# Four graph layers on one core: another order on VectorE, the deep layers in one block, and kept rows in the last layer

## The chip, the core and the metric

The kernel runs on one core of a Trainium2 chip. The metric is the device time of one execution in microseconds (us); that of several executions is given as their median. TensorE (PE) multiplies matrices into PSUM, VectorE (DVE) and ScalarE (ACT) work element by element, GpSimd (POOL) issues the indirect transfers (gathers and scatters by a list of row numbers), and SyncE (SP) issues dense transfers. Each engine has its own queue of instructions and waits on semaphores for the others.

## The reference

3125 nodes with 256 features and 50000 edges `src` to `dst`, sorted by `dst`. Four layers follow one another, each as

```
x = layernorm(x + layer(x))
layer 0: three times  h = relu(layernorm(mlp((1 + eps) h + sum of h[src] by dst) + h))
layer 1: eight heads of 64:
    e = leaky_relu(s_src[src] + s_tgt[dst], 0.2);  alpha = softmax of e by dst
    out = elu(concat(sum of alpha * h[src] by dst) @ Wo + bo)
layer 2: h = x @ in_W + in_b
    three times  h = relu((h + sum of h[src] by dst) @ W1 + b1) @ W2 + b2
    out = concat(all h) @ out_W + out_b
layer 3: four heads of 64 on the same edges:
    feats = relu(x @ W1 + b1) @ W2 + b2
    e = leaky_relu(relu([feats[row], feats[col], elem] @ A1 + ab1) @ A2 + ab2, 0.2)
    w = exp(e - max e)
    out = (sum of w * feats[col] by row) / (sum of w by row)
```

In layer 3 `row` is `src` and `col` is `dst`, and `elem` is the edge's weight.

## The kernel before

Nodes are held in 25 tiles of 128; the deep layers go through them in five fifths (`NST`) of five tiles. Layers 0 and 2 sum over neighbours with a dense table of edge counts as the matrix; layers 1 and 3 go edge by edge. An edge list is cut into chunks of 128 edges, each of which belongs to one tile of target nodes. For a chunk GpSimd gathers 128 rows by an indirect transfer, VectorE builds a one-hot matrix of the targets ("same"), and TensorE adds the weighted rows to their targets by a product with it.

**Second layer, `gat_messages`.** 444 chunks in 74 groups of `GC1` = 6, with two buffers for everything. For a group VectorE turns targets into a one-hot (`onehot`), TensorE picks the target's score parts out of a table (`rows`), VectorE adds the three parts and makes the scores (`scores`), ScalarE takes the exponential and weights the second half of the heads with it, VectorE weights the first half (`messages`), TensorE multiplies by `same` (`merge`, two chunks into one accumulator `PS[q]`), and VectorE adds the three accumulators to the running sums of their tiles (`add`). Which tiles these are stands in a list in SBUF, from which VectorE and TensorE load three numbers into registers for each group (`tiles_of`, `TENSOR_LOAD`). In VectorE's order the load and the three adds of a group stand between the scores, `same` and messages of the next one.

**Deep layers, `deep_gin`.** `conv_layers` is called for layer 0 alone and then for layers 1 and 2. In a layer TensorE sums over neighbours from the table `TAB` in SBUF (`neighbour_sum`, feature block by feature block, `fb`), multiplies by the weights (`product`), and VectorE makes the rows of the next table in `HL` (`tiles`). GpSimd writes a fifth of them to the tensor `tab2` in memory; at the start of the next layer ScalarE's queue loads all five fifths back. `last_share` lets SP load the last table in the same way.

**Last layer.** `att_nodes` writes for every node a row `att_col` of 516 numbers for the scores and a row `att_ft` of 256 features. `att_scores` takes 416 chunks with a ring of eight rows (`ROWC`): GpSimd gathers a row of 2064 bytes, TensorE gives the source's part, VectorE adds, ScalarE reduces it to the edge's score. `att_merge` gathers the 256 features of the same edges again, four chunks (`RING`) to a group, two buffers: VectorE weights heads 0 and 1 of all four in one instruction, ScalarE the rest, TensorE merges, VectorE adds four accumulators, and each add waits on a semaphore for the one ahead of it.

## Time and profile before

| | us |
|---|---|
| median of 3 runs (lowest, highest) | 6382.92 (6379.15, 6384.94) |
| the profiled execution | 6394.56 |
| its span on the core | 6392.8 |
| of it: messages of the second layer (2741 to 3455) | 714 |
| deep layers (3657 to 4840), share of the last table (to 4950) | 1183 and 110 |
| attention rows (4950 to 5182), edge scores (to 5730), last merge (5747 to 6320) | 232, 548 and 573 |

The profile is that of one execution. Over its span TensorE is busy 57%, VectorE 55%, GpSimd 43% and ScalarE 26%. A busy share over the whole span says little, since each stage has another limit; so the trace is read by stretches of time. In a row of a table of stretches stand the start and end, the length, then busy time (and number of instructions) of PE, PEld (weight loads), DVE, ACT and POOL, the clock granted to TensorE as a share of its full speed, the busy share of the core's 16 DMA engines and what they moved. In a row of a timeline stand start and duration, the engine, the line of the kernel, the instruction with what it writes and reads, and in brackets how long the engine was idle before it and what ended the wait ("issue": nothing that the profile shows). A q behind an engine (DVEq, PEldq) marks its sequencer.

### The profile page before, as it was taken

What the parts mean: (1) busy time and instruction counts of PE and PEld (TensorE: products, weight loads), DVE (VectorE), ACT (ScalarE), POOL (GpSimd) and SP (SyncE); (2) the same over time, 40 slices, a digit from 0 to 9 for tenths busy, and PEclk for the clock granted to TensorE, in tenths of its full rate; (3) what the DMA queues carried; (4) which work ended last, traced back from release to release, by engine and by line L of the source; (5) the groups of instructions that cost most, each with busy time, mean ns of one, the idle gap of its engine ahead of it and who ended that gap; (6) DMA issues with size and microseconds to landing.
All of it is one profiled execution on the core that took longest, in us unless ns stands there. A gap on an engine that the chain in (4) does not pass through costs nothing. (4 is left out here: it accounts for less than half of the span.)

```text
span 6392.8 us, 88691 instructions
## 1 busy us (share of the span) xinstructions
PE 3630.6 (57%) x24239; PEld 2646.9 (41%) x24240; DVE 3486.1 (55%) x5888; ACT 1640.8 (26%) x6997; POOL 2732.0 (43%) x2501
## 2 busy tenths in 40 slices
PE   1111112499963111057777787999996967755552
PEld 1111110267642111045555454666665645543331
DVE  3444437643344999967776432221222369995554
ACT  0000002010011011057775000000001359984442
POOL 3777770357630000056662044123330047767773
PEclk9999999999986555578888898999998988877776
DMA  6333320233313111066664233213211157763334
GB/s 221 60 59 59 59 26 3 58 104 111 110 50 133 26 31 26 21 169 192 191 193 97 88 99 113 69 60 110 69 43 63 45 160 232 233 180 99 98 98 104
DMA packets 441839, 632.98 MB, mean 99 GB/s; under 512 B 197114, under 2 KB 323899, under 8 KB 440696
## 3 DMA queue, kind: packets, MB, share of 16 engines
q0 software_dynamic: 176448, 306.93, 19.5%
q1 hardware_dynamic: 178312, 290.98, 14.2%
q10 hardware_dynamic: 86960, 33.59, 2.0%
q8 instruction: 62, 1.02, 0.1%
q14 instruction: 57, 0.47, 0.0%
HBM read 564.11 MB, written 66.96 MB: 99 GB/s over the span
## 5 line engine op out<-in xcount | busy, mean ns | idle before, releaser
L1117 POOL DMA_INDIRECT ge_g<-gat_src,ge_ix x444 | 422.4, 951 | 1173.4 <-PEq L1222 902.1
L373 POOL DMA_INDIRECT counts<-val,idx x392 | 650.4, 1659 | 234.6 <-issue 129.2
L558 PE MATMUL ps<-dc_c,dg_tab 128*128 128x384 f16 x2500 | 695.3, 331 | 49.3 <-DMA dg_tab<-tab 40.9
L559 PE MATMUL ps<-dc_c,dg_tab 128*128 128x256 f16 x2500 | 687.3, 276 | 0.0
L1019 DVE CUSTOM_DVE_ANT_0 gm_junk<-gm_ab,gm_mask 128x3200 bf16<-128x3200 f32 x200 | 684.5, 3486 | 0.0
L1984 POOL DMA_INDIRECT as_c<-att_col,ae_ix x416 | 407.4, 979 | 473.4 <-POOLq L123 346.9
L1244 PE MATMUL ps<-ge_m,ge_s 128*128 128x260 f32 x1776 | 494.9, 445 | 186.6 <-ACT ge_m L1215 182.6
L1423 POOL DMA_INDIRECT list<-rec,addr x392 | 387.8, 989 | 422.6 <-POOLq L123 235.9
L352 PE MATMUL ps<-ones,same 128*128 128x1 bf16 x3136 | 124.6, 165 | 767.1 <-DVEq L323 767.1
L1244 PEld LDWEIGHTS ps<-ge_m,ge_s 128*128 128x128 f32 x1776 | 391.4, 224 | 268.4 <-DVE gat_sums L1166 185.7
L2039 ACT ACTIVATE as_j<-as_y 128x129 f32<-128x129 f32 x1664 | 492.6, 298 | 27.2 <-DVE as_y L2012 26.1
L2122 POOL DMA_INDIRECT aw_f<-att_ft,ae_ix x416 | 421.9, 1014 | 140.3 <-issue 72.5
L2198 PE MATMUL ps<-aw_m,aw_s 128*128 128x260 f32 x832 | 316.5, 546 | 278.2 <-ACT aw_m L2184 278.2
L2060 PE MATMUL ps<-ae_rt,as_st 128*128 x2496 | 380.6, 323 | 163.7 <-DVE as_y L2005 80.8
L626 POOL DMA_INDIRECT list<-rec,addr x392 | 413.5, 1055 | 132.3 <-issue 132.3
L1215 ACT ACTIVATE ge_m<-ge_g,ge_m 128x64 f32<-128x64 f32 x1776 | 431.9, 333 | 9.1
L352 PEld LDWEIGHTS ps<-ones,same 128*128 128x128 bf16 x3136 | 110.3, 104 | 770.6 <-DVEq L323 770.6
L994 PE MATMUL ps<-ident,gm_c 128*128 128x128 f16 x625 | 70.6, 310 | 602.3 <-DMA gm_c<-counts 602.3
L2060 PEld LDWEIGHTS ps<-ae_rt,as_st 128*128 128x128 bf16 x2496 | 280.9, 113 | 263.4 <-issue 178.3
L2198 PEld LDWEIGHTS ps<-aw_m,aw_s 128*128 128x128 f32 x832 | 215.9, 272 | 378.7 <-ACT aw_m L2184 334.8
L1446 DVE TENSOR_TENSOR dc_zt<-ps,dg_st 128x384 f32<-128x384 f32 x100 | 44.4, 486 | 539.4 <-PE ps L559 481.5
L558 PEld LDWEIGHTS ps<-dc_c,dg_tab 128*128 128x128 f16 x2500 | 247.7, 99 | 218.4 <-issue 31.7
(319 smaller groups left out, 7634.5 us busy)
## 6 DMA issues: line engine op xcount, KB each, us to landing
gin_c<-counts SPq DMA_DIRECT2D x75, 800.0 KB, 4.9
dc_c<-counts SPq DMA_DIRECT2D x75, 800.0 KB
rows<-src_row SPq DMA_DIRECT2D x49, 512.0 KB
rows<-dst_row SPq DMA_DIRECT2D x49, 512.0 KB
counts<-zeros SPq DMA_DIRECT2D x25, 800.0 KB, 14.9
gm_c<-counts ACTq DMA_DIRECT2D x25, 800.0 KB, 4.9
tab<-dc_hl POOLq DMA_DIRECT2D x15, 1280.0 KB
ge_lo<-lo SPq DMA_DIRECT2D x74, 192.0 KB, 3.5
```

The source lines that it names most:

```text
L373: pool.indirect_dma_start(out=T["counts"], out_offset=bass.IndirectOffsetOnAxis(ap=IX[:, h, k:k + 1], axis=0), in_=VA[:, h, k:k + 1], in_o ...
L558: pe.matmul(ps[:, 0:HALF], w, C[:, q, s % ST, 0:HALF], start=first, stop=end, skip_group_check=True)
L559: m = pe.matmul(ps[:, 512:512 + REST], w, C[:, q, s % ST, HALF:SW], start=first, stop=end, skip_group_check=True)
L626: pool.indirect_dma_start(out=T["list1"], out_offset=bass.IndirectOffsetOnAxis(ap=K["addr1"][:, c:c + 1], axis=0), in_=K["rec1"][:, c, :], ...
L1019: done.append(ch.run(dve.tensor_tensor_reduce(out=J[:, q % 2, :], in0=AB[:, q, :], in1=MK[:, h, :], scale=1.0, scalar=-FAR, op0=ALU.subtra ...
L1117: pool.indirect_dma_start(out=G[:, n % 2, k, :], out_offset=None, in_=T["gat_src"], in_offset=bass.IndirectOffsetOnAxis(ap=IX[:, c:c + 1], ...
L1215: act.activation(o[:, q * HID:(q + 1) * HID], x[:, q * HID:(q + 1) * HID], ACT.Copy, scale=M[:, h, k, 1, GB + q:GB + q + 1]).then_inc(s_ma, 1)
L1244: m = pe.matmul(PS[q][:, 512 * b:512 * b + GB + HB], S[:, h, k, :], M[:, h, k, b, :], start=k % 2 == 0, stop=k % 2 == 1)
L2039: act.activation(J[:, k % 2, q, :], Y[:, k % RING, q * ATT:(q + 1) * ATT], ACT.Copy, accum_out=E[:, h, k * PH + q:k * PH + q + 1]).then_in ...
L2060: m = pe.matmul(o, S[:, h, k, :], RT[:, j, bass.ds(tiles[k], 1), u].rearrange("p a w -> p (a w)"), start=j == 0, stop=j == PARTS - 1)
L2122: pool.indirect_dma_start(out=F[:, n % 2, k, :], out_offset=None, in_=T["att_ft"], in_offset=bass.IndirectOffsetOnAxis(ap=IX[:, c:c + 1], ...
L2198: pe.matmul(PS[k][:, 512 * h:512 * h + PW], S[:, h, k, :], M[:, h, k, :], start=True, stop=True).then_inc(s_mg, 1)
```

## The change

Six places change.

- **Setup.** The pad entries of the second layer's edge list point to an added row of `gat_src` with zero features and scores of -1e30 (before: row 0), which SP writes once.
- **`gat_messages`, VectorE's order.** A one-hot is built two groups ahead and the scores and `same` one group ahead. A group's round is: two message instructions of three chunks each, the load of the tile numbers, three adds in a row for the group before, one-hot of the group after next, scores and `same` of the next. The three small instructions that add the parts become one reduce; the minimum with 0 goes; GpSimd's gathers of a group signal one semaphore.
- **Deep layers in one block.** `conv_layers` runs all three layers. VectorE writes the last fifth of a layer's table straight into `TAB`; the other four are stored as before, and ScalarE's queue loads each as soon as the last round of sums has let go of that fifth of the counts. `last_share` loads nothing.
- **`att_nodes`.** `att_col` holds whole rows (516 + 256 numbers, 3088 bytes); an added tensor `att_sc` holds the 516 alone, `att_ft` the 256 as before: three stores for a tile in place of two.
- **`att_scores`.** The first of every four chunks is gathered as a whole row from `att_col`, the others from `att_sc`. SP writes the 256 features of the whole rows in order to a tensor `spill`.
- **`att_merge`.** SP loads the kept chunk densely from `spill`, GpSimd gathers three of four chunks (312 in place of 416). The feature buffers become four (`FB`). Messages and `same` come in halves of two chunks, the adds are those of the group two back, and they alternate with the halves.

The core of the diff, in that order:

```diff
-        "gat_src": dram("gat_src", [NP, GW], F32),
+        "gat_src": dram("gat_src", [NP + 1, GW], F32),
...
-        "att_col": dram("att_col", [NODES, AW], F32),
+        "att_col": dram("att_col", [NODES, AW + PF], F32),
+        "att_sc": dram("att_sc", [NODES, AW], F32),
         "att_ft": dram("att_ft", [NODES, PF], F32),
+        "spill": dram("spill", [SLOTS // RING, P, KEPT, PF], F32),
...
+            ch(dve.memset(LZ1[:, :, :], -1.0))
+            dve.memset(LZ1[:, :, 0], float(NP)).then_inc(s_fill, 1)
+            ch(dve.memset(NO[:, :], 0.0))
+            dve.memset(NO[:, GH:], -FARAWAY).then_inc(s_fill, 1)
...
-                rows = PS[3][:, 512 * h:512 * h + GC1 * RW].rearrange("p (k j w) -> p k j w", k=GC1, j=PARTS)
-                ch(dve.tensor_copy(R[:, :, :], rows[:, :, 0, :]))
-                ch(dve.tensor_tensor(R[:, :, :], R[:, :, :], rows[:, :, 1, :], ALU.add))
-                ch(dve.tensor_tensor(R[:, :, :], R[:, :, :], rows[:, :, 2, :], ALU.add))
+                rows = PS[3][:, 512 * h:512 * h + GC1 * RW].rearrange("p (k j w) -> p k w j", k=GC1, j=PARTS)
+                ch(dve.tensor_reduce(R[:, :, :], rows, AX.X, ALU.add))
                 dve.sem_inc(s_rused, 1)
-                for k in range(GC1):
-                    dve.wait_ge(s_g[h][k], 16 * (turn + 1))
+                dve.wait_ge(s_g[h], 16 * GC1 * (turn + 1))
...
-                ch(dve.tensor_tensor(E[:, 0, :, :], E[:, 1, :, :], R[:, :, HEADS:], ALU.subtract))
-                dve.tensor_scalar(X[:, h, :, :], E[:, 0, :, :], 0.0, None, ALU.min).then_inc(s_e, 1)
+                dve.tensor_tensor(X[:, h, :, :], E[:, 1, :, :], R[:, :, HEADS:], ALU.subtract).then_inc(s_e, 1)
...
-            def messages(n, h, ks):
+            def messages(n, h):
                 dve.wait_ge(s_x, n + 1)
                 dve.sem_inc(s_taken, 1)
-                for k in ks:
-                    o, x = message(h, k, 0)
-                    dve.tensor_tensor(o.rearrange("p (h o) -> p h o", h=HB), x.rearrange("p (h o) -> p h o", h=HB),
-                                      M[:, h, k, 0, GB:].unsqueeze(2).broadcast_to([P, HB, HID]), ALU.mult).then_inc(s_md, 1)
-
-            def group(n, h, turn, after, ahead):
-                if ahead:
-                    onehot(n + 1, 1 - h, turn + h)
+                for k in (slice(0, 3), slice(3, GC1)):
+                    dve.tensor_tensor(M[:, h, k, 0, 0:GB].rearrange("p k (h o) -> p k h o", h=HB),
+                                      G[:, h, k, 0:GB].rearrange("p k (h o) -> p k h o", h=HB),
+                                      M[:, h, k, 0, GB:].unsqueeze(3).broadcast_to([P, 3, HB, HID]), ALU.mult).then_inc(s_md, 1)
+
+            def ahead(n, h, turn):
                 scores(n, h, turn)
-                if after:
-                    tiles = tiles_of(n - 1)
-                    add(n - 1, 0, tiles[0])
                 same(n, h)
-                if after:
-                    add(n - 1, 1, tiles[1])
-                messages(n, h, range(2))
-                if after:
-                    add(n - 1, 2, tiles[2])
-                messages(n, h, range(2, GC1))
...
+            def group(n, h, turn):
+                messages(n, h)
+                tiles = tiles_of(n - 1)
+                for q in range(NQ1):
+                    add(n - 1, q, tiles[q])
+                if not (isinstance(n, int) and n == NG1 - 2):
+                    onehot(n + 2, h, turn + 1)
+                ahead(n + 1, 1 - h, turn + h)
```

```diff
+                    if j < LATE:
+                        pool.wait_ge(s_hl, l * LATE + j + 1)
+                        pool.dma_start(tab_d[j], HL[:, :, :]).then_inc(s_tabout, 16)
...
+            def tiles(l, j, late=False):
+
+                if not late:
+                    dve.wait_ge(s_drain, l * LATE + j + 1)
+                    dve.sem_inc(s_taken, 1)
...
+                    rows = TAB[:, LATE * ST + i, :] if late else HL[:, i, :]
+                    split16(ch, dve, HF[:, 0, :], rows[:, 0:F2], rows[:, F2:])
+                if late:
+                    dve.sem_inc(s_tab[LATE], 16)
+                else:
+                    dve.sem_inc(s_hl, 1)
...
+                tiles(l, LATE, late=True)
+                if l < LAYERS - 1:
+                    sums(l + 1, 0)
...
+                for q in range(LATE):
+                    act.wait_ge(s_cout[q], NST * (l + 1) + 1)
+                    act.wait_ge(s_drain, l * LATE + q + 2)
+                    load_table(act, T, TAB, s_tab, q)
```

```diff
-        @block.sync
-        def _(sp):
-            for q in range(ST):
-                load_table(sp, T, TAB, s_tab, q)
...
-                sp.dma_start(T["att_col"][t * TN:(t + 1) * TN, :], CB[0:TN, t % 2, 0:AW]).then_inc(s_out[t % 2], 16)
+                sp.dma_start(T["att_col"][t * TN:(t + 1) * TN, :], CB[0:TN, t % 2, :]).then_inc(s_out[t % 2], 16)
+                sp.dma_start(T["att_sc"][t * TN:(t + 1) * TN, :], CB[0:TN, t % 2, 0:AW]).then_inc(s_out[t % 2], 16)
                 sp.dma_start(T["att_ft"][t * TN:(t + 1) * TN, :], CB[0:TN, t % 2, AW:]).then_inc(s_out[t % 2], 16)
...
+            def keep(n, h, turn):
+                for q in range(ROWC // RING):
+                    for k in range(q * RING, q * RING + KEPT):
+                        sp.wait_ge(s_c[k], 16 * (n + 1))
+                    sp.dma_start(T["spill"][bass.ds(n * (ROWC // RING) + q, 1), :, :, :].rearrange("a p k n -> (a p) k n"),
+                                 C[:, q * RING:q * RING + KEPT, AW:]).then_inc(s_spill[q], 16)
+
+            def keep_on(n, h, turn):
                 sp.wait_ge(s_st, n + 1)
                 targets(n + 2, h)
+                keep(n, h, turn)
                 sp.wait_ge(s_sum, ROWC * (n + 3))
                 lengths(n + 2, h)
...
+                kept = c % RING < KEPT
                 if c >= ROWC:
                     pool.wait_ge(s_used, c + 1)
-                pool.indirect_dma_start(out=C[:, k, :], out_offset=None, in_=T["att_col"],
+                    if kept:
+                        pool.wait_ge(s_spill[k // RING], 16 * (c // ROWC))
+                pool.indirect_dma_start(out=C[:, k, :] if kept else C[:, k, 0:AW], out_offset=None,
+                                        in_=T["att_col"] if kept else T["att_sc"],
                                         in_offset=bass.IndirectOffsetOnAxis(ap=IX[:, c:c + 1], axis=0)).then_inc(s_c[k], 16)
...
+            def turn_on(n, f, turn):
+                sp.wait_ge(s_md, 2 * (n + 1))
+                sp.sem_inc(s_taken3, 1)
+                sp.wait_ge(s_ma, RING * (PH - VH) * (n + 1))
+                sp.sem_inc(s_taken3, 1)
+                load(n + FB, f)
...
+            for n in range(SG):
+                if n >= FB:
+                    pool.wait_ge(s_md, 2 * (n - FB + 1))
+                    pool.wait_ge(s_ma, RING * (PH - VH) * (n - FB + 1))
+                for k in range(KEPT, RING):
+                    c = n * RING + k
+                    pool.indirect_dma_start(out=F[:, n % FB, k, :], out_offset=None, in_=T["att_ft"],
+                                            in_offset=bass.IndirectOffsetOnAxis(ap=IX[:, c:c + 1], axis=0)).then_inc(s_fg[n % FB], 16)
...
+            def messages(n, f, turn, ks):
+                h = f % 2
+                dve.wait_ge(s_f[f], 16 * (turn + 1))
+                dve.wait_ge(s_fg[f], TURN * (turn + 1))
                 dve.wait_ge(s_w, n + 1)
...
+            def group(n, f, turn, last=False):
+                h = f % 2
+                messages(n, f, turn, A2)
+                tiles = tiles_of(n - 2)
+                add(n - 2, h, 0, tiles[0])
+                messages(n, f, turn, B2)
+                add(n - 2, h, 1, tiles[1])
+                if not last:
+                    same(n + 1, 1 - h, A2)
+                add(n - 2, h, 2, tiles[2])
+                if not last:
+                    same(n + 1, 1 - h, B2)
+                add(n - 2, h, 3, tiles[3])
+
```

In the order of instructions, VectorE in the message loop of the second layer stood like this, from the score operations on (`ge_e`, `ge_x`: scores; `ge_ti`: the list of tiles; `gat_sums`: the running sums; `ge_s`: `same`; `ge_m`: messages):

```order
L1149 TENSOR_TENSOR ge_e<-ge_e,ge_r 128x48
L1150 TENSOR_SCALAR ge_x<-ge_e 128x48
L1157 ISA
L1157 TENSOR_LOAD ge_ti
L1157 ISA x6
L1162 ISA
L1163 REGISTER_ALU
L1166 ISA
L1166 TENSOR_TENSOR gat_sums<-gat_sums,ps 128x520
L1153 ISA
L1153 TENSOR_TENSOR ge_s<-iof,ge_lc 128x768
```

In the changed kernel the loop of VectorE begins so:

```order
L1178 TENSOR_TENSOR ge_m<-ge_g,ge_m 128x3x256 x2
L1163 ISA
L1163 TENSOR_LOAD ge_ti
L1163 ISA x6
L1168 ISA
L1169 REGISTER_ALU
L1172 ISA
L1172 TENSOR_TENSOR gat_sums<-gat_sums,ps 128x520
```

The load of the tile numbers has moved from behind the last score operation to behind the two message instructions, and `same` from behind the first add to the end of the round.

In the last merge VectorE stood like this (`ae_ti`: the list of tiles; `aw_m`: messages; `ae_sums`: the running sums; `aw_s`: `same`):

```order
L2140 TENSOR_TENSOR aw_m<-aw_f,aw_m 128x4x128
L2145 ISA
L2145 TENSOR_LOAD ae_ti
L2145 ISA x8
L2150 REGISTER_ALU
L2151 REGISTER_ALU
L2154 ISA
L2154 TENSOR_TENSOR ae_sums<-ae_sums,ps 128x260
L2150 REGISTER_ALU
L2154 ISA
L2154 TENSOR_TENSOR ae_sums<-ae_sums,ps 128x260
```

In the changed kernel it stands like this:

```order
L2193 TENSOR_TENSOR aw_m<-aw_f,aw_m 128x2x128
L2198 TENSOR_LOAD ae_ti
L2198 ISA x8
L2207 ISA
L2207 TENSOR_TENSOR ae_sums<-ae_sums,ps 128x260
L2193 TENSOR_TENSOR aw_m<-aw_f,aw_m 128x2x128
L2207 ISA
L2207 TENSOR_TENSOR ae_sums<-ae_sums,ps 128x260
L2183 TENSOR_TENSOR aw_s<-iof,ae_lc 128x256
L2207 ISA
L2207 TENSOR_TENSOR ae_sums<-ae_sums,ps 128x260
```

The load now stands behind half of the messages, and between two adds there is half of the messages or half of `same`.

## Rows read from the trace of the kernel before

**Rows 1.** Busy time by stretch, granted clock, DMA share and GB/s (table of stretches).
```profile
0.00:73.00 73.00, 0.00 (x0) 0.01 (x1) 7.06 (x13) 0.00 (x0) 1.61 (x12) 1.00 0.91 355
...
2741.00:3455.00 714.00, 510.32 (x2220) 414.37 (x2220) 512.41 (x1333) 497.24 (x1887) 422.42 (x444) 0.85 0.68 186
...
3657.00:4840.00 1183.00, 1083.22 (x6500) 726.92 (x6500) 321.72 (x582) 38.25 (x100) 401.38 (x407) 0.96 0.25 81
...
5182.00:5730.00 548.00, 380.62 (x2496) 280.88 (x2496) 528.98 (x884) 514.88 (x3381) 407.39 (x416) 0.82 0.77 227
...
5747.00:6320.00 573.00, 316.52 (x832) 215.91 (x832) 318.00 (x628) 232.33 (x936) 421.90 (x416) 0.73 0.35 95
```

**Rows 2.** Timeline of the message stage, VectorE: start, length, line, instruction, [idle before].
```profile
3049.70 0.69 DVE L1166 TENSOR_TENSOR gat_sums<-gat_sums,ps 128x520 f32 x1
...
3055.33 0.37 DVE L1150 TENSOR_SCALAR ge_x<-ge_e 128x48 f32<-128x48 f32 x1
...
3057.46 0.70 DVE L1166 TENSOR_TENSOR gat_sums<-gat_sums,ps 128x520 f32 x1 [1.76 <-PE ps L1244]
...
3058.94 0.69 DVE L1166 TENSOR_TENSOR gat_sums<-gat_sums,ps 128x520 f32 x1
...
3068.42 0.69 DVE L1166 TENSOR_TENSOR gat_sums<-gat_sums,ps 128x520 f32 x1
```

**Rows 3.** Timeline of the last merge, and the loads of its tile numbers.
```profile
6003.97 1.29 POOL L2122 DMA_INDIRECT aw_f<-att_ft,ae_ix  x1 [0.30 <-issue]
...
6004.79 0.69 DVE L2140 TENSOR_TENSOR aw_m<-aw_f,aw_m 128x512 f32<-128x512 f32 x1 [0.35 <-ACT aw_m L2179]
...
6006.77 0.43 DVE L2154 TENSOR_TENSOR ae_sums<-ae_sums,ps 128x260 f32 x1 [1.29 <-issue]
...
6007.43 0.43 DVE L2154 TENSOR_TENSOR ae_sums<-ae_sums,ps 128x260 f32 x1 [0.23 <-DVE ae_sums L2154]
...
6010.03 0.69 DVE L2140 TENSOR_TENSOR aw_m<-aw_f,aw_m 128x512 f32<-128x512 f32 x1 [0.27 <-ACT aw_m L2179]
...
L2145 DVEq TENSOR_LOAD <-ae_ti x3: 340/343/345, 6004.9 to 6015.5; - x3
```

**Rows 4.** TensorE's waits in the deep layers, and the timeline at their end.
```profile
PE ps L558 <- DMA dg_tab<-tab: 40.9, 6, 29.5
...
4834.42 0.90 POOL L1427 DMA_DIRECT2D tab<-dc_hl  x1 [34.99 <-DVEq L1467]
...
4849.55 4.00 PE L1374 MATMUL ps<-ident,dg_tab 128*128 128x128 f16 x40 [19.20 <-DMA dg_tab<-tab]
```

**Rows 5.** VectorE by line, 2741 to 3455: busy us, mean ns | idle before, releasers.
```profile
L1166 DVE TENSOR_TENSOR gat_sums<-gat_sums,ps 128x520 f32 x222 | 153.2, 690 | 140.5 <-PE ps L1244 97.7 <-issue 42.9
...
L1153 DVE TENSOR_TENSOR ge_s<-iof,ge_lc 128x768 f32<-128x768 f32 x74 | 70.3, 951 | 0.0
...
L1134 DVE TENSOR_SCALAR ge_st<-ge_lo,part 128x768 bf16<-128x768 bf16 x74 | 30.5, 414 | 0.4 <-DVE gat_sums L1126 0.4
...
L1147 DVE TENSOR_TENSOR ge_e<-ge_g,ge_r 128x48 f32<-128x48 f32 x74 | 15.5, 209 | 44.1 <-DVE ge_r L1142 37.6 <-DMA ge_g<-gat_src,ge_ix 6.5
```

**Rows 6.** ScalarE by line, the same stretch.
```profile
L1209 ACT ACT_TABLE_LOAD x37 | 47.5, 1283 | 139.6 <-DVE ge_x L1150 139.6
```

**Rows 7.** Table of stretches for the padding at the end of the message stage.
```profile
3389.00:3436.00 47.00, 34.73 (x147) 27.98 (x146) 31.37 (x86) 30.75 (x115) 27.51 (x29) 0.82 0.91 168
```

**Rows 8.** ScalarE's wait in the attention rows: us in total, times, longest.
```profile
ACT an_cb L1814 <- DMA att_ft<-an_cb: 45.7, 15, 4.3
```

**Rows 9.** DMA queues, 5190 to 5715: packets, MB, share of 16 engines.
```profile
q0 software_dynamic: 32532, 107.47, 69.6%
...
q1 hardware_dynamic: 8529, 13.38, 8.6%
```

**Rows 10.** TensorE's loads of tile numbers, and its matmuls around one of them.
```profile
L1226 PEldq TENSOR_LOAD <-ge_ti x3: 766/778/782, 3044.8 to 3063.6; - x3
...
3060.20 7.21 PE L1244 MATMUL ps<-ge_m,ge_s 128*128 128x260 f32 x24 [2.01 <-ACT ge_m L1215]
```

More of the change, by code:

```diff
@@ L1088, in gat_messages @@
     s_lo = [n_(f"lo{h}") for h in range(2)]
[L1089 removed]
+    s_g = [n_(f"in{h}") for h in range(2)]
     RW = PARTS * 2 * HEADS
@@ L1193, in _ @@
-            ch.reset()
-            with dve.Fori(0, NG1 // 2 - 1) as it:
-                group(2 * it + 1, 1, it, True, True)
-                group(2 * it + 2, 0, it + 1, True, True)
-                ch.reset()
-            group(NG1 - 1, 1, NG1 // 2 - 1, True, False)
-            tiles = tiles_of(NG1 - 1)
-            for q in range(NQ1):
-                add(NG1 - 1, q, tiles[q])
+            onehot(0, 0, 0)
+            onehot(1, 1, 0)
+            ahead(0, 0, 0)
+            messages(0, 0)
@@ L1203, in _ @@
+            group(NG1 - 3, 1, NG1 // 2 - 2)
+            group(NG1 - 2, 0, NG1 // 2 - 1)
+            messages(NG1 - 1, 1)
+            for n in (NG1 - 2, NG1 - 1):
+                tiles = tiles_of(n)
+                for q in range(NQ1):
+                    add(n, q, tiles[q])
         @block.scalar
```

329 lines of the change are left out of this document (167 added, 162 removed).

## The prediction

> **What bounds the kernel now.** I read the table of stretches first, then inside each stretch that the change touches the groups of instructions, the timeline of one or two rounds, the waits and the queues. The profiled execution took 6394.56 us, 11.6 us more than the median of the runs; the sums below are made against the profiled execution, and at the end 11.6 us come off.
>
> In the message stage of the second layer, 2741 to 3455 [rows 1], no engine is busy for more than 72% of 714 us: TensorE 510, VectorE 512, ScalarE 497, GpSimd 422. What sets the pace is VectorE's own loop, in which one thing follows the other. Its second add of a group starts at 3049.70, then at 3058.94 and 3068.42 [rows 2]: 9.24 and 9.48 us, so 9.36 us a group. After the last score operation starts at 3055.33, nothing runs on VectorE until the add at 3057.46: 2.13 us, put down to TensorE, whose sum had to be waited for too [rows 2]; but in the last layer the same hole, 1.98 us from the start of the instruction ahead (6004.79) to the add (6006.77), is put down to issue alone [rows 3]. In both places the instruction between is the load of the tile numbers into registers. In the last layer it starts at 6004.9, 0.1 us after the *start* of a 0.69 us multiply [rows 3]: the loads and the register work behind them run beside the instruction ahead, and then hold the queue for some 2 us counted from that instruction's start, whether that lasts 0.37 us [rows 2] or 0.69 [rows 3].
>
> In the deep layers TensorE is the bound, 1083 of 1183 us [rows 1]; its holes are waits for tables coming back from memory, 40.9 us in six waits [rows 4], and at the end of the block 19.2 us more, ahead of 4849.55 [rows 4]. In the edge score stage VectorE is busy 529 of 548 us, ScalarE 515, and 416 gathers keep GpSimd at 407 plus some 0.30 us of issue each (as in the row at 6003.97 [rows 3]), so 532: three engines run at one pace [rows 1], with the DMA engines at 0.77. In the last merge no engine passes 422 of 573 us; a group takes 5.24 us (6004.79 to 6010.03 [rows 3]), and VectorE's series in it is again message, tile numbers, four adds, compare.
>
> **The change, part by part.**
>
> *VectorE order of the message stage.* A group is now: messages A and B (768 elements each, in place of six of 256), tile numbers, three adds in a row, one-hot, one reduce, three small score operations, compare. From the start of message A I count 2.13 us to the first add [rows 2], if the sequencer hands both messages over and starts the load at once. A and B themselves last 2 x 0.95 us if they cost what the 768-element compare costs [rows 5], so they lie inside the 2.13. Two adds at 0.69 [rows 5] plus the 0.23 us that an add waits for the add ahead [rows 3], and a third without: 2.53. One-hot 0.41 [rows 5]. The reduce of 288 elements out of PSUM is not in the trace: above the 0.21 us of a 48-element operation, below the 0.69 us of the add of 520 elements [rows 5]; I take 0.50, by size. Three score operations at 0.24 with their gaps (0.21 busy [rows 5]): 0.72. Compare 0.95. Sum 7.24, and as back-to-back instructions overlap by some hundredths, 7.2 us. The next messages need the exponentials. Behind the last score operation lie the exponential and, in 37 of 74 groups, the load of its table of 1.28 us [rows 6], about 1.9 us in all; the compare covers 0.95, so these groups take 0.95 us more, 7.7 us on average. GpSimd needs 6 x (0.95 + 0.30) = 7.5 us for its gathers [rows 1, 3], ScalarE 497/74 = 6.7 [rows 1]: both under it, just. The gain is 9.36 - 7.7 = 1.66 us in 70 groups. The last 26 chunks are padding that all fetch one row; there 29 gathers took 47 us with the DMA engines at 0.91 [rows 7], 1.6 us each, so the last four groups cannot fall below 9.7 and I count 1 us each. **-120 us**; the floor of GpSimd would give -138, and a load that starts only with message B gives 0.95 x 74 = 70 less, -50.
>
> *Deep layers in one block.* Four fifths of a layer's table are loaded while TensorE still works on the last sums, and the last fifth is written by VectorE into the table without the way over memory. The six waits go: -40.9 [rows 4]. At the end VectorE has written its last tile before GpSimd's store at 4834.42, and TensorE starts at 4849.55 [rows 4]: that store, the barrier and the load, 15.1 us, go too. **-56 us**. What could come instead: five megabytes of table beside four of counts in the same 25 us. The stretch runs at a DMA share of 0.25 [rows 1], so I keep only a loss of a quarter as bound: -42.
>
> *Attention rows.* Each of 25 tiles is stored three times, 644 KB in place of 386. ScalarE's waits for these stores are 45.7 us [rows 8]; with two thirds more bytes they would grow by 31 at most, by nothing if the issue is what they wait for. **+6**, nearer to nothing, since the three stores of a tile travel together.
>
> *Edge scores.* Every fourth gather carries 1 KB more, and the 1 KB is written out again. At today's pace the gathers' 69.6% [rows 9] become 69.6 x (1 + 1024/8256) = 78.2; the other transfers stay 8.6 for 13.4 MB [rows 9], and the 13.2 MB written out cost as much by that row, 8.5: together 95%. The padding stretch shows the engines at 0.91 over 47 us when they are what is waited for [rows 7]. So there is no room left, or a little too little: 95/91 of 525 us is +23, twice the price for the writing (read and write) +70, and nothing if larger packets go faster. SP waits for each kept row before it issues the store, and behind this wait stands its load of the next lengths, wanted two rounds later. **+8**.
>
> *Last merge.* GpSimd gathers three chunks of four: 3 x (1.01 + 0.30) = 3.9 us a group where it took 5.3 [rows 1, 3]. VectorE: 1.98 from the start of message A to the first add [rows 3] (only half a message lies under the load), then half a message, half a compare twice, at about 0.37 (half of 0.69 [rows 3], and 0.03 for a second start), and four adds of 0.43 [rows 3]; as an unrelated instruction stands between any two adds, the 0.23 us wait goes: 1.98 + 3 x 0.37 + 4 x 0.43 = 4.8, less seven overlaps of some 0.05: 4.5 us. The dense load of the kept chunk is on SP's queue, three groups ahead. TensorE has 316.5/104 = 3.0 us of work a group, ScalarE 2.2 [rows 1]. Today's group lies between the 5.24 us of these rows and 573/104 = 5.51 with the stage's start; with 5.35 the gain is 0.85 x 104 = **-88**; at GpSimd's pace it would be -150, at a VectorE group of 4.8 -57.
>
> *Setup.* Two more fills and one small store; VectorE is busy 7 of the first 73 us, in which the DMA engines work at 0.91 [rows 1]: 0 (without that cover some 5).
>
> Sum: -120 - 56 + 6 + 8 - 88 = -250: 6394.6 becomes 6144.6, and against the median some 6133. I put down **6130**.
>
> **What the trace says of the tile load.** The largest doubt is whether VectorE's sequencer runs past message B while A still executes; all loads of tile numbers on VectorE before follow an instruction that had been waited for. The nearest row is TensorE's: its load of 3063.6 runs while the 24 matmuls that began at 3060.20 go on for 7.21 us, to 3067.41 [rows 10], so that sequencer is far ahead of its array. The Trainium skill (Advanced Engine Details and Errata, Engine Queue Depths) gives VectorE a queue of 8 and TensorE one of 64. By that rule the load starts under message A, and the sum is 6130 as it stands; without any queue it is 6200. No row here shows two waiting instructions on VectorE ahead of a load.
>
> **Rivals.**
> *A, the load starts with message B*: for it, that no row shows otherwise on VectorE; against it TensorE's row. 0.95 us x 74 = 70: **6200**. Chance 0.16.
> *B, the DMA engines become the bound of the edge scores*: for it 95% worked out above; against it that packets of 3 KB may be cheaper by the byte. +23 to +70 in place of 8, say +50: **6172**. Chance 0.14.
> *C, GpSimd is held up by the denser VectorE*: a gather of 1.29 us at 6003.97 [rows 3] stands where most take 0.95 [rows 1], while VectorE compares. If all took 1.29 + 0.30, a message group would need 9.5 us, no gain, and a merge group 4.8, 31 less: 6130 + 120 + 31 = **6281**. Against it: in the edge scores VectorE is busy 97% and the mean is 407.4/416 = 0.98 [rows 1]. Chance 0.04. The Trainium skill (GPSIMD Engine Reference, Specifications) says that GpSimd's SBUF interface is shared with VectorE and contends with instructions that have two SBUF inputs, which the longer messages are. By that rule the time goes toward 6281; this trace shows a mean 3% over the common 0.95 at 97% load, so it bears it out little.
> *D, the kept chunk's slot comes free too late* (the other side): a slot of the ring of eight is refilled after gather, landing, SP's turn, and landing of the store; one round is 8 x 1.28 = 10.3 us. Each of 104 kept chunks would have to hold GpSimd by 250/104 = 2.4 us before the whole change is lost, and 2.5 before it is slower by 0.2%: a gap of two rounds' length plus 5 us in all, which needs transfers twice as slow as today's. It comes only on top of a saturated B: **6400**. Chance 0.02.
> *E, the merge runs at GpSimd's pace* (-150): **6068**. Chance 0.06. The forecast itself: 0.58, with a range of its own from 6085 to 6175.
>
> **How the numbers follow.** 0.2% is 13 us, about what a measurement here can tell. All cases but D lie far below 6370: faster 0.97, same 0.01, slower 0.02. The range from 6055 to 6230 takes in A, B and E, and leaves out C, D and A together with B.
>
> **What would show it.** Right: adds of the message stage 7.5 to 7.9 us apart, with the first add some 2.1 us after the start of message A, and GpSimd's step of 1.25 nearly unbroken; no wait of the deep sums for tables; in the last merge groups of 4.4 to 4.7 us, and TensorE waiting there for VectorE. Wrong: 0.9 us or more of issue between message B's end and the first add; waits of GpSimd or VectorE for gathers or stores in the edge scores; waits for tables at the start of a deep layer; gathers over 1.1 us.

## The result and the profile after

The changed kernel takes 6232.97 us (median of 4, 6230.99 to 6233.78) against 6383.39 (median of 4): ratio 0.9765, interval 0.9748 to 0.9782. The profiled execution took 6233.08 us with a span of 6231.3, against 6394.56 and 6392.8. The forecast was 6130, in a range from 6055 to 6230: faster, as said, but by 150 us in place of 253.

Each stage begins with an instruction that is easily found in both traces, so the 161.5 us between the two spans can be laid out by stages:

| from ... to | before | after | change | forecast |
|---|---|---|---|---|
| start to the first gather of the second layer | 2741.1 | 2736.6 | -4.5 | 0 |
| that to the last sum of the second layer | 714.6 | 640.4 | -74.2 | -120 |
| its output, folding of the deep weights | 203.6 | 203.3 | -0.3 | 0 |
| deep layers, to the first product of the attention rows | 1280.0 | 1217.4 | -62.6 | -56 |
| attention rows, edge list, to the first score gather | 242.9 | 295.4 | +52.5 | +6 |
| edge scores and weights, to the first merge gather | 565.4 | 585.3 | +19.9 | +8 |
| last merge, to the last sum | 570.4 | 478.5 | -91.9 | -88 |
| output | 74.8 | 74.4 | -0.4 | 0 |

The first stage moves by some microseconds from run to run without an edit (2733 to 2745 in the runs below), so its -4.5 means nothing. In the same way runs without an edit there took 581 to 589 us for the edge scores and 474 to 479 for the last merge; the message stage stays within 640.4 to 641.5. Three rows carry the miss: the messages gave 46 us less than forecast, the attention rows cost 46 more, the edge scores 12 more.

The message stage of the changed kernel in the table of stretches, with the columns of [rows 1]:

```profile
2736.00:3377.00 641.00, 481.61 (x2220) 393.56 (x2220) 460.22 (x816) 497.29 (x1887) 477.44 (x444) 0.89 0.75 207
```

In the message stage GpSimd is now busy 477 us where it was 422 [rows 1], with the same 444 gathers. The groups of instructions of this stage, three of VectorE and the gathers:

```profile
L1172 DVE TENSOR_TENSOR gat_sums<-gat_sums,ps 128x520 f32 x222 | 154.4, 696 | 59.8 <-DVE gat_sums L1172 30.7 <-issue 16.8 <-PE ps L1256 12.1
...
L1178 DVE TENSOR_TENSOR ge_m<-ge_g,ge_m 128x768 f32<-128x768 f32 x148 | 134.9, 952 | 38.6 <-ACT ge_m L1221 38.6
...
L1154 DVE TENSOR_TENSOR ge_e<-ge_g,ge_r 128x48 f32<-128x48 f32 x74 | 16.0, 216 | 72.9 <-DMA ge_g<-gat_src,ge_ix 71.8 <-DVE ge_r L1150 1.1
...
L1127 POOL DMA_INDIRECT ge_g<-gat_src,ge_ix x444 | 477.4, 1075 | 1044.6 <-PEq L1234 902.3 <-ACT ge_m L1227 88.6 <-issue 48.4
```

A gather takes 1.075 us on average, not 0.95, and VectorE's first score operation (L1154) has a wait for gathers of 71.8 us; 6.5 us of it stood there before [rows 5]. With 0.30 us of issue, six gathers take 8.25 us. That is the pace: in the timeline of the stage one compare (L1159) follows the other at 3042.31, 3050.54 and 3058.97, 8.23 and 8.43 us apart.

```profile
3042.31 0.95 DVE L1159 TENSOR_TENSOR ge_s<-iof,ge_lc 128x768 f32<-128x768 f32 x1
...
3042.86 1.22 POOL L1127 DMA_INDIRECT ge_g<-gat_src,ge_ix  x1 [0.30 <-issue]
...
3043.18 1.82 DVE L1178 TENSOR_TENSOR ge_m<-ge_g,ge_m 128x768 f32<-128x768 f32 x2
...
3044.38 1.44 POOL L1127 DMA_INDIRECT ge_g<-gat_src,ge_ix  x1 [0.30 <-DVE ge_m L1178]
...
3045.16 0.70 DVE L1172 TENSOR_TENSOR gat_sums<-gat_sums,ps 128x520 f32 x1 [0.16 <-PE ps L1256]
...
3050.54 0.95 DVE L1159 TENSOR_TENSOR ge_s<-iof,ge_lc 128x768 f32<-128x768 f32 x1
...
3058.97 0.95 DVE L1159 TENSOR_TENSOR ge_s<-iof,ge_lc 128x768 f32<-128x768 f32 x1
```

Two things can be read here. First, the tile numbers cost nothing any more: the messages start at 3043.18 and the first add at 3045.16, 1.98 us later, and only 0.16 us of that is idle. VectorE's load of the numbers began at 3043.1, together with the first of the two messages, as the forecast had it:

```profile
L1163 DVEq TENSOR_LOAD <-ge_ti x3: 741/743/751, 3043.1 to 3059.8; - x3
```

The Trainium skill (Advanced Engine Details and Errata, Engine Queue Depths) gives VectorE a queue of 8; this row agrees with it. Second, the gathers at 3042.86 and 3044.38 are the slow ones. The compare ends at 3043.26 and the first of them at 3044.08, 0.82 us later; the messages end at 3045.00 and the second gather at 3045.82, again 0.82 later. Over the whole stage 119 of the 444 gathers take more than 1.05 us.

In the attention rows the waits of ScalarE for the stores have doubled against [rows 8], and TensorE waits behind them:

```profile
ACT an_cb L1830 <- DMA att_ft<-an_cb: 94.1, 15, 7.6
...
PE ps L1871 <- ACTq L1833: 35.5, 10, 4.9
```

The timeline, and behind it the stretch from one copy to the next, show why. The copy at 4951.54 needs the buffer of two tiles before and has waited 5.66 us; the three stores of that buffer were issued at 4937.54, 4938.49 and 4939.19, the last of them done at 4941.49, so for ten microseconds it was not the issue that was missing.

```profile
4937.54 0.90 SPq L1760 DMA_DIRECT2D att_col<-an_cb  x1
...
4938.49 0.66 SPq L1761 DMA_DIRECT2D att_sc<-an_cb  x1
...
4939.19 2.30 SPq L1762 DMA_DIRECT2D att_ft<-an_cb  x1
...
4945.00 0.60 ACT L1830 ACTIVATE an_cb<-ps 125x516 f32<-125x516 f32 x1 [7.60 <-DMA att_ft<-an_cb]
...
4951.54 0.60 ACT L1830 ACTIVATE an_cb<-ps 125x516 f32<-125x516 f32 x1 [5.66 <-DMA att_ft<-an_cb]
```

```profile
4945.00:4951.54 6.54, 4.66 (x12) 3.35 (x12) 1.31 (x2) 0.88 (x3) 0.00 (x0) 0.56 0.32 121
```

The stores flow all the time, at 121 GB/s, with the DMA engines busy for 0.32, which is the time of five of the sixteen. A tile's three stores hold 125 rows of 3088, 2064 and 1024 bytes, 772 KB: 6.4 us at that rate, and the copies stand 6.54 us apart. Within a group of five tiles it is the bytes that set the pace.

The deep layers went nearly as forecast. Of TensorE's waits for transfers there only the first one, for counts, is left (the first row); none is for tables [rows 4]. At the end (the next two rows, of the timeline) VectorE starts its last write into the table at 4705.96 and TensorE starts on it 1.85 us later. TensorE is also busy 6.3 us less for the same 6910 products (1137.4 us, 1143.7 before), at a granted clock of 0.97 in place of 0.95. With the 40.9 us of waits that are gone and the 19.2 us at the end that became 4.9, that makes 61.6 of the 62.6.

```profile
PE ps L568 <- DMA dc_c<-counts: 8.3, 1, 8.3
```

```profile
4705.96 0.69 DVE L499 TENSOR_TENSOR dg_tab<-dc_hf,dg_tab 128x512 f16<-128x512 f32 x1
...
4707.81 4.32 PE L1385 MATMUL ps<-ident,dg_tab 128*128 128x128 f16 x40 [4.85 <-ACTq L1588]
```

In the edge scores GpSimd waits more than before: 31.4 us put down to "DVE as_y", in place of 15.8. That name stands for the last of two things waited for, the ring's slot, and in 17 further cases it is plainly the store of the kept rows. VectorE in turn waits 19.0 us for ScalarE, in place of 3.8. The queues carry 118.5 and 26.3 MB in 535 us, 86% of the DMA engines' time against 78 [rows 9].

```profile
POOL as_c L2012 <- DVE as_y L2034: 31.4, 68, 2.6
...
POOL as_c L2012 <- DMA spill<-as_c: 6.6, 17, 1.3
...
DVE as_y L2034 <- ACT as_j L2068: 19.0, 37, 1.9
```

```profile
q0 software_dynamic: 31917, 118.52, 70.6%
...
q1 hardware_dynamic: 22806, 26.27, 15.6%
```

In the last merge two groups stand in this timeline, from one message A to the next: 4.83 and 4.54 us, forecast 4.5. From message A to the first add it is 1.98 us, as in [rows 3], with 1.57 us idle in it; GpSimd now waits for VectorE.

```profile
5930.32 0.41 DVE L2193 TENSOR_TENSOR aw_m<-aw_f,aw_m 128x256 f32<-128x256 f32 x1
...
5932.30 0.43 DVE L2207 TENSOR_TENSOR ae_sums<-ae_sums,ps 128x260 f32 x1 [1.57 <-issue]
...
5935.15 0.43 DVE L2193 TENSOR_TENSOR aw_m<-aw_f,aw_m 128x256 f32<-128x256 f32 x1 [0.36 <-issue]
...
5937.27 0.42 DVE L2207 TENSOR_TENSOR ae_sums<-ae_sums,ps 128x260 f32 x1 [1.70 <-PE ps L2273]
...
5938.30 0.94 POOL L2170 DMA_INDIRECT aw_f<-att_ft,ae_ix  x1 [1.52 <-DVE aw_m L2193]
...
5939.69 0.41 DVE L2193 TENSOR_TENSOR aw_m<-aw_f,aw_m 128x256 f32<-128x256 f32 x1
```

### The profile page after: what moved, and what is told of

The parts are those of the page before. It is cut to its first block and busy times, and to the rows that moved or that the text cites. A ratio compares the mean times of both kernels' runs of the same rounds, so it can differ in the third digit from the quotient of the medians.

```text
span 6231.3 us, 89476 instructions
## 1 busy us (share of the span) xinstructions
PE 3625.1 (58%) x24239; PEld 2594.5 (42%) x24240; DVE 3425.8 (55%) x5579; ACT 1642.9 (26%) x6997; POOL 2666.0 (43%) x2394
## 3 DMA queue, kind: packets, MB, share of 16 engines
q1 hardware_dynamic: 208236, 321.35, 15.8%
## 5 line engine op out<-in xcount | busy, mean ns | idle before, releaser
L1127 POOL DMA_INDIRECT ge_g<-gat_src,ge_ix x444 | 477.4, 1075 | 1044.6 <-PEq L1234 902.3
L1256 PE MATMUL ps<-ge_m,ge_s 128*128 128x260 f32 x1776 | 465.6, 425 | 141.1 <-ACT ge_m L1227 129.4
L2068 ACT ACTIVATE as_j<-as_y 128x129 f32<-128x129 f32 x1664 | 492.8, 298 | 42.6 <-DVE as_y L2041 40.7
L1256 PEld LDWEIGHTS ps<-ge_m,ge_s 128*128 128x128 f32 x1776 | 371.1, 213 | 212.2 <-DVE gat_sums L1172 138.5
L2273 PE MATMUL ps<-aw_m,aw_s 128*128 128x260 f32 x832 | 331.7, 523 | 168.0 <-ACT aw_m L2259 83.8
L2170 POOL DMA_INDIRECT aw_f<-att_ft,ae_ix x312 | 296.2, 949 | 167.1 <-DVE aw_m L2193 92.9
L2012 POOL DMA_INDIRECT as_c<-att_sc,ae_ix x312 | 305.9, 980 | 98.2 <-issue 72.9
L1524 ACT ACTIVATE dg_st<-ps 128x384 f32<-128x384 f32 x100 | 38.3, 434 | 1106.8 <-PE ps L1385 1105.6
## 6 DMA issues: line engine op xcount, KB each, us to landing
tab<-dc_hl POOLq DMA_DIRECT2D x12, 1280.0 KB
dg_tab<-tab ACTq DMA_DIRECT2D x12, 1280.0 KB
```

The source lines that it names most:

```text
L1127: pool.indirect_dma_start(out=G[:, n % 2, k, :], out_offset=None, in_=T["gat_src"], in_offset=bass.IndirectOffsetOnAxis(ap=IX[:, c:c + 1], ...
L1256: m = pe.matmul(PS[q][:, 512 * b:512 * b + GB + HB], S[:, h, k, :], M[:, h, k, b, :], start=k % 2 == 0, stop=k % 2 == 1)
L2068: act.activation(J[:, k % 2, q, :], Y[:, k % RING, q * ATT:(q + 1) * ATT], ACT.Copy, accum_out=E[:, h, k * PH + q:k * PH + q + 1]).then_in ...
L2273: pe.matmul(PS[k][:, 512 * h:512 * h + PW], S[:, h, k, :], M[:, h, k, :], start=True, stop=True).then_inc(s_mg, 1)
```

## The experiments

Each edits the changed kernel, except "the deep layers alone", which puts one part of the change into the kernel before. Stage lengths are those of the table above, from one profile; the totals are medians of four.

**Four buffers for the attention rows.**

```diff
...
-            nc.sbuf_tensor("an_rb", [P, 2, AW], F32) as RB, nc.sbuf_tensor("an_cb", [P, 2, AW + PF], F32) as CB, \
+            nc.sbuf_tensor("an_rb", [P, 2, AW], F32) as RB, nc.sbuf_tensor("an_cb", [P, 4, AW + PF], F32) as CB, \
...
-                    if t >= 2:
-                        act.wait_ge(s_out[t % 2], 48 * (t // 2))
+                    if t >= 4:
+                        act.wait_ge(s_out[t % 4], 48 * (t // 4))
...
```

> The changed kernel, but the rows of the attention nodes go through four buffers in place of two before they are stored. Theory (round trip): what grew from 243 to 295 us is ScalarE's wait for the stores of the tile two back (94.1 us in 15 waits, 45.7 before), since three stores of a tile take 6 to 8 us from the first issue to the last landing; with four buffers these waits fall under 25 us and the stage gives back 35 to 55 us, about 6180 to 6198 in all. Rival (byte rate): the stores move at some 120 GB/s whatever the buffers, 645 KB a tile, and a burst of five tiles still has to wait for the queue; then under 15 us come back.

Measured: 6195.48 us, ratio 0.9712 (0.9695 to 0.9728). The stage takes 254.7 us in place of 295.4, 40.7 less; ScalarE no longer waits for stores at all, only for TensorE:

```profile
ACT an_cb L1830 <- PE ps L1873: 49.0, 25, 2.5
```

So it was the two buffers through which the stores held ScalarE up. The bytes still go at about 120 GB/s, and they are what remains at the end of the stage: the load of the edge list, which SP issues when all stores have landed, starts 25.0 us after the last copy ends, in place of 7.7 before the change. The 12 us more than before lie there.

**Six messages, and the compare's row in PSUM.** Two ways to take away the long VectorE instructions with two SBUF operands: by length, or by operand.

```diff
...
-                for k in (slice(0, 3), slice(3, GC1)):
+                for k in (slice(i, i + 1) for i in range(GC1)):
...
```

> The changed kernel, but VectorE's messages of the second layer are again six instructions of 256 elements in place of two of 768; the order stays. Theory (port held for one instruction): a gather of GpSimd that falls on a long VectorE instruction waits for its end and then takes 0.82 us, so its mean of 1.075 us falls to 0.98 to 1.02 with shorter instructions, the message stage from 641 us to 605 to 630, and VectorE's wait for gathers (71.8 us) shrinks; the first add still comes about 2.1 us after the first message starts, if the sequencer runs six instructions ahead. Rival (the transfers themselves are slower at a DMA share of 0.75): the mean of a gather stays at 1.05 or more and the stage within 5 us of 641.

```diff
...
+            ch(dve.tensor_copy(PS[3][:, 512:512 + P], K["iof"][:, :]))
...
-                dve.tensor_tensor(S[:, h, :, :], K["iof"][:, :].unsqueeze(1)
+                dve.tensor_tensor(S[:, h, :, :], PS[3][:, 512:512 + P].unsqueeze(1)
...
```

> The changed kernel, but the compare that builds the one-hot of the targets in the second layer reads its row of numbers from PSUM in place of SBUF, so it has one SBUF operand instead of two; for that the score parts of a group use one PSUM bank in place of two by turns. Theory (port held for one instruction with two SBUF operands): gathers that fall on the compare no longer slow down, those that fall on the messages still do: mean from 1.075 to 1.00 to 1.04 us, the stage 10 to 25 us shorter. Rival 1 (transfers slower): mean stays at 1.07, stage as it was or some us longer for the single bank. Rival 2 (any long VectorE instruction holds GpSimd up, whatever it reads): also no change of the mean.

Measured: six messages 6217.41 us, ratio 0.9746 (0.973 to 0.9763), stage 626.3; row in PSUM 6217.71, ratio 0.9745 (0.9729 to 0.9761), stage 621.3 against 640.4. The groups of gathers, and then the timeline, with six messages:

```profile
L1127 POOL DMA_INDIRECT ge_g<-gat_src,ge_ix x444 | 460.9, 1038 | 1046.7 <-PEq L1234 902.3 <-ACT ge_m L1227 75.7 <-issue 47.9
```

```profile
3046.23 2.10 DVE L1178 TENSOR_TENSOR ge_m<-ge_g,ge_m 128x256 f32<-128x256 f32 x6 [1.00 <-ACT ge_m L1221]
...
3048.56 0.70 DVE L1172 TENSOR_TENSOR gat_sums<-gat_sums,ps 128x520 f32 x1 [0.23 <-issue]
...
3052.73 0.95 DVE L1159 TENSOR_TENSOR ge_s<-iof,ge_lc 128x768 f32<-128x768 f32 x1
...
3052.87 1.62 POOL L1127 DMA_INDIRECT ge_g<-gat_src,ge_ix  x1 [0.30 <-issue]
```

The mean fell to 1.038 us; 0.98 to 1.02 was expected. The gather at 3052.87 still meets the compare, which ends at 3053.68, and ends 0.81 us later. The first add comes 2.33 us after the first of six messages, with 0.23 us idle: the sequencer is ahead of several.

The same with the compare's row in PSUM:

```profile
L1127 POOL DMA_INDIRECT ge_g<-gat_src,ge_ix x444 | 455.1, 1025 | 1045.3 <-PEq L1235 899.5 <-ACT ge_m L1228 84.4 <-issue 53.2
```

```profile
3046.84 0.95 DVE L1160 TENSOR_TENSOR ge_s<-ps,ge_lc 128x768 f32<-128x768 f32 x1
...
3046.98 0.95 POOL L1127 DMA_INDIRECT ge_g<-gat_src,ge_ix  x1 [0.30 <-issue]
...
3052.17 0.41 DVE L1145 TENSOR_SCALAR ge_st<-ge_lo,part 128x768 bf16<-128x768 bf16 x1
...
3052.28 1.13 POOL L1127 DMA_INDIRECT ge_g<-gat_src,ge_ix  x1 [0.30 <-ACT ge_m L1228]
...
3056.06 1.83 DVE L1179 TENSOR_TENSOR ge_m<-ge_g,ge_m 128x768 f32<-128x768 f32 x2 [1.00 <-ACT ge_m L1222]
...
3056.21 1.63 POOL L1127 DMA_INDIRECT ge_g<-gat_src,ge_ix  x1 [0.30 <-issue]
```

The compare is as long as ever (0.95 us), but the gather that starts 0.14 us into it now takes 0.95 us, where the one that started 0.14 us into it with six messages took 1.62; the gather at 3056.21, inside the messages, still takes 1.63. Counted over the traces: in the changed kernel 114 gathers begin in the compare or in a message with at least 0.25 us of it left, and each of them ends 0.81 to 0.84 us after it; with the row in PSUM 42 begin so in the compare, and none takes more than 0.97. In the adds, which read PSUM too, 99 begin so in the changed kernel, and none takes more than 0.96.

So it is not the load of the DMA engines (0.77 of their time over this stage, 0.75 in the changed kernel), nor any long VectorE instruction, but one whose inputs all lie in SBUF, and a gather waits for its end. That goes for the compare and the messages, with two operands each, and also for the one-hot, which reads a bf16 row and one number per partition: the gather at 3052.28, 0.11 us into it, takes 1.13 us, as do 20 of 23 that begin there (over 1.05). The Trainium skill (GPSIMD Engine Reference, Specifications) says that GpSimd's SBUF interface is shared with VectorE and contends with instructions that have two SBUF inputs. The traces agree, with 1.62 against 0.95 us.

**Order of SP's stores in the edge scores.**

```diff
...
                 targets(n + 2, h)
-                keep(n, h, turn)
-                sp.wait_ge(s_sum, ROWC * (n + 3))
-                lengths(n + 2, h)
+                keep(n, range(1))
+                sp.wait_ge(s_sum, ROWC * (n + 2))
+                lengths(n + 1, 1 - h)
+                keep(n, range(1, ROWC // RING))
...
```

> The changed kernel, but in the edge scores SP issues the lengths one turn later, between the two stores of kept chunks, so that the first store of a turn no longer waits behind the sums of the group before. Theory (SP's order): GpSimd's waits for the stores and the VectorE waits that follow from them go, 8 to 18 us of the 585 us from the first score gather to the first merge gather come back. Rival (DMA engines at 0.86 of their time): transfers are late whatever the order, under 4 us come back.

Measured: 6242.17 us, ratio 0.9783 (0.9767 to 0.98), 9 us above the changed kernel; the stage takes 592.3 us, 7 more, and more than in any run without an edit there (up to 589.4). The theory fell: this order brings nothing back. As it also lets the lengths come a turn later and sets the second store behind a wait for sums, it does not show that SP's order costs nothing.

**A ring of four for the kept rows.**

```diff
...
-    with nc.sbuf_tensor("as_c", [P, ROWC, AW + PF], F32) as C, nc.sbuf_tensor("as_y", [P, RING, AW], F32) as Y, \
+    with nc.sbuf_tensor("as_c", [P, ROWC, AW], F32) as C, nc.sbuf_tensor("as_kc", [P, 4, AW + PF], F32) as KC, nc.sbuf_tensor("as_y", [P, RING, AW], F32) as Y, \
...
-                    if kept:
-                        pool.wait_ge(s_spill[k // RING], 16 * (c // ROWC))
...
+                if kept and c >= 4 * RING:
+                    pool.wait_ge(s_spill[r], 16 * (c // (4 * RING)))
...
```

> The changed kernel, but the whole rows of the edge scores get a ring of four of their own, so that a kept slot is needed again only after 16 chunks in place of 8. Theory (ring too short): gather, landing, SP's store and its landing take about as long as the 10.3 us of eight chunks, GpSimd waits for the store and VectorE runs dry behind it; with 16 chunks these waits go and the stage falls from 585 us to 564 to 574. Rival (DMA engines at 0.86 are the bound): the waits move from the stores to the gathers, and the stage stays at 580 or above.

Measured: 6216.16 us, ratio 0.9728 (0.9712 to 0.9745); the stage takes 566.8 us, as before the change (565.4), with the same bytes. The waits of GpSimd and VectorE:

```profile
POOL as_c L2014 <- DVE as_y L2037: 18.3, 60, 0.3
...
DVE as_y L2037 <- ACT as_j L2071: 6.3, 13, 0.8
```

So the DMA engines were not the bound, though 86% busy (88% here, 5105 to 5640); eight chunks were too short a time for gather, landing, store and landing.

**All four chunks gathered, no kept rows.**

```diff
...
-                sp.dma_start(T["att_col"][t * TN:(t + 1) * TN, :], CB[0:TN, t % 2, :]).then_inc(s_out[t % 2], 16)
...
-                for k in range(KEPT, RING):
+                for k in range(RING):
...
```

> The changed kernel without the kept rows: the rows of att_col are not stored, all chunks of the edge scores gather short rows, nothing is written out in order, and the merge gathers four chunks of four, in the new order of VectorE and with four buffers. Theory (the order alone gives the merge its gain up to GpSimd's pace): attention rows 243 us and edge scores 565 as before the change, the merge 535 to 550 at four gathers of 1.25 to 1.30 us a group, so 6215 to 6235 in all: the kept rows give the merge what they cost the two stages ahead. Rival (the kept rows carry the merge's gain): the merge is back at 565 to 570 and the whole at 6240 to 6260.

Measured: 6234.56 us, ratio 0.9758 (0.9742 to 0.9775), the same as the changed kernel. Attention rows 240.8, edge scores 565.9, merge 548.8 us. The kept rows thus save 70.3 us in the merge and cost 74.0 in the two stages ahead; the new order alone brings 21.6 (570.4 to 548.8). A group takes 5.22 us there (message A to message A), four gathers of 1.25 and little more:

```profile
5853.59 0.42 DVE L2183 TENSOR_TENSOR aw_m<-aw_f,aw_m 128x256 f32<-128x256 f32 x1 [0.67 <-ACT aw_m L2242]
...
5858.81 0.43 DVE L2183 TENSOR_TENSOR aw_m<-aw_f,aw_m 128x256 f32<-128x256 f32 x1 [0.71 <-ACT aw_m L2242]
```

**The deep layers alone**, in the kernel before (`deep_gin`, `conv_layers` and `last_share` of the change; the diff is that of the change).

> The kernel before with only the three functions of the deep layers changed (one block, the last fifth straight into the table). Theory (the stretches add up): 55 to 63 us less than before, 6320 to 6328. Rival (the gain of 62.6 us in that stretch of the changed kernel came in part from elsewhere, from the shift of transfers at the start): under 50 us.

Measured: 6324.66 us, ratio 0.9898 (0.9882 to 0.9915), 1217.2 us from the first table to the attention rows, against 1280.0: 62.8, the 62.6 of the table above. The stages add up.

**Four edits together** (four buffers, six messages, row in PSUM, ring of four).

> The changed kernel with four buffers for the attention rows, six messages, the compare's row in PSUM and the ring of four for kept rows. If the effects of the single edits add up (about 38, 15, 15 and, expected, 12 to 20 us): 6145 to 6155. Theory (port): the two edits of the message stage help on different gathers, so their gains add, mean of a gather 0.96 to 0.99 us, stage 600 to 612. Rival (after either edit another engine holds the stage): together not under 618.

Measured: 6147.64 us, ratio 0.9616 (0.96 to 0.9632). The total lies in the range of the sum, but not for its reason alone: the message stage takes 616.7, between the two forecasts, 24 us of the 33 that the two edits gave singly, and the last merge, which none of the four edits touches, took 5 us less in this run (473.8). The gathers are back at 0.977 us, and what VectorE waits for has changed (second fence):

```profile
L1127 POOL DMA_INDIRECT ge_g<-gat_src,ge_ix x444 | 433.8, 977 | 1067.2 <-PEq L1235 904.8 <-ACT ge_m L1228 79.7 <-DVE ge_m L1179 43.6
```

```profile
DVE ge_m L1179 <- ACT ge_m L1222: 38.4, 38, 1.5
...
DVE ge_e L1155 <- DMA ge_g<-gat_src,ge_ix: 13.9, 7, 3.2
```

38 waits of 1.0 us for the exponential, one in every group with a table load: the term of 0.95 us in the prediction.

**Fewer table loads.** ScalarE's loop gets a body of twelve groups, alone and with the four edits.

```diff
...
-            in_turn(act, weighted, NG1)
+            with act.Fori(0, NG1 // 12) as it:
+                for g in range(12):
+                    weighted(12 * it + g, g % 2, it)
...
```

> The changed kernel, but ScalarE's loop over the groups of the second layer has a body of twelve groups in place of two, so that the table of the exponential is loaded 7 times in place of 37. Theory (GpSimd, slowed by the port, holds the stage at 8.25 us a group, and the groups with a table load only share its place): little comes back, 0 to 12 us of the stage's 640. Rival (VectorE's series with the table load holds it, as the prediction had it): 30 loads less at about 1.0 us, 25 to 30 us.

> All edits of the run before last (four buffers, six messages, the compare's row in PSUM, ring of four) and ScalarE's body of twelve groups. Theory (with the gathers back near 0.95 us VectorE's series holds the stage, and 38 waits of 1.0 us for the exponential stand in it): 15 to 30 us less than with the four edits, the stage 588 to 602 us, the whole 6118 to 6133, near GpSimd's floor of 444 x 1.27 = 564 and the start. Rival (GpSimd still holds it): under 8 us less.

Measured alone: 6224.29 us, ratio 0.9764 (0.9747 to 0.978), stage 632.4, 8 less, with 6 table loads in place of 37; VectorE's waits moved to the gathers, from 71.8 to

```profile
DVE ge_e L1154 <- DMA ge_g<-gat_src,ge_ix: 105.7, 71, 3.4
```

With the four edits: 6121.55 us, ratio 0.9604 (0.9588 to 0.962), stage 598.2, 18.5 less than with the four alone; the waits for the exponential are gone but for 7.5 us, and the gathers are waited for again:

```profile
DVE ge_e L1155 <- DMA ge_g<-gat_src,ge_ix: 47.6, 53, 3.1
...
DVE ge_m L1179 <- ACT ge_m L1222: 7.5, 7, 1.5
```

So in the changed kernel GpSimd holds the stage, and behind it, close, stands VectorE's series with the table loads. This last version is faster than both kernels: 0.9604 of the time before, where the change alone reaches 0.9765.

## Why the prediction was wrong

**The message stage** (-120, measured -74). The step that failed is "GpSimd needs 6 x (0.95 + 0.30) = 7.5 us for its gathers ... both under it, just". The new order put VectorE's long instructions, compare and messages, back to back into the time of the gathers, and some two of six gathers waited for their ends: 6 x (1.075 + 0.30) = 8.25. This was rival C, with a chance of 0.04. I argued it away with the edge scores, where VectorE is busy 97% and a gather takes 0.98; but there every second instruction reads PSUM, and each lasts 0.69. In that very trace 264 of the 416 gathers begin in the one that reads PSUM, and none takes more than 0.96; 29 begin in the other, which reads SBUF alone, with at least 0.25 us of it left, and they take 1.16 to 1.39. The mean over another mix of operands hid them. C's price was too high in turn: not all gathers are held, so the gain shrank to 74 and did not vanish.

The rest of the series held: the load of the tile numbers lies under the messages (1.98 against 2.13), so rival A was wrong; the reduce takes 0.45 us (0.50 taken); the exponential's wait in 38 groups is there.

**The attention rows** (+6, measured +52.5). The step that failed is "nearer to nothing, since the three stores of a tile travel together". Their buffer comes free with the last of them, and that is a question of bytes: 121 GB/s in the groups of five tiles, 6.4 us for a tile. The bytes are wrong in the sum too: 644 KB leaves out the third store; it is 772 KB in place of 386, twice as much. Scaled so, the 45.7 us would have become 91.4, and 94.1 were measured; the bound of 31 rested on 644. The growth of 48.4 us comes in almost whole, as 15 copies wait in line with TensorE: from the first product to the last copy the stage is 46.6 us longer, and from there to the first score gather 5.9.

**The edge scores** (+8, measured +19.9). The term was mis-sized, and its cause is that of rival D, the kept slot that comes free too late, at 0.19 us for each of 104 kept chunks and far from the 2.4 that would have lost the change. Rival B, the DMA engines as the bound, is shown wrong: with the longer ring the same bytes cost no more than one run differs from the next (566.8 against 565.4, and 567.6 in the run with the deep layers alone). The 95% of the sum was 86% in the trace. Why SP's other order made it 7 us worse stays open.

**Right**: the deep layers (-62.6 for -56, the rest with the clock), the merge (-92 for -88), setup and the sign. The kept rows themselves, though, earned nothing: the 70.3 us that they save in the merge are spent on them in the two stages ahead. The three misses are 46 + 46 + 12 = 104; in the other five stages 16 us more came than forecast, so the profiled execution ends 88.5 us above the 6144.6 that the sum made of its own time (6394.6 - 250), at 6233.1. The rest of the 103 us to 6130 is the profiled execution of before, which lay 11.6 above the median and was taken off for the forecast, and 3 us of rounding: the changed kernel's own profiled execution lies at its median.

## What to carry to other kernels

When a stage is near the floor of a second engine, that floor has to be read under the new neighbours, not as its mean in the old order: look which single instructions are slower than the rest, and what ran on the other engine when they began. A store added to a buffer of two is paid whole in each turn of the buffer, if the copy into it lies in line with the bound: add up its bytes, divide by the rate that the trace shows for such stores in a burst, and count the buffers that are to hide it. And a transfer that follows on another in the same slot needs the ring for both ways: here twice the ring was worth 19 us, at the same bytes.

## What the hardware showed that was not expected

A gather of GpSimd that begins in a VectorE instruction whose inputs all lie in SBUF ends 0.81 to 0.84 us after that instruction's end (114 cases in the message stage of the changed kernel), so one gather loses up to 0.7 us; with one operand in PSUM it loses nothing. A gather that begins with the instruction is not held: in the last merge of the changed kernel 89 begin within 0.06 us of a compare's start, and none takes more than 0.95. The stores of 125 rows from SP's queue ran at 121 GB/s with the DMA engines busy for 0.32 of the time, with five packets under way for most of it. Why five, and whether another number of rows would change it, no run here shows. And at 88% of their time the DMA engines did not hold the edge scores up by anything that can be measured here.
